# Splitting queries and keys into three bf16 terms ahead of the transposes, from the fifth batch on

### What does this kernel compute?

```python
x = x + _L0_xattn_ref(_layernorm(x), ctx_512, ctx_512)
x = x + _L0_ffn_ref(_layernorm(x), w_gate, w_up, w_down)

# _L0_xattn_ref
scores = jnp.einsum('bkgsd,bktd->bkgst', qh, kh) / scale   # D = 16, four query heads share a key head
weights = jax.nn.softmax(scores, axis=-1)
out = jnp.einsum('bkgst,bktd->bkgsd', weights, vh)

# _L0_ffn_ref
gate = _mx_linear(x, w_gate)            # einsum(_q_act(x), _q_w(w))
up = _mx_linear(x, w_up)
return _mx_linear(jax.nn.silu(gate) * up, w_down)
```

### What was edited?

For batches five to eight the terms are made before the transposes. ScalarE casts `qc` to bf16 (`qs[0]`), GpSimd subtracts that from `qc` in place, ScalarE casts the rest (`qs[1]`), GpSimd subtracts again and writes the third term (`qs[2]`); each is one instruction of 640 columns for each half of the rows. TensorE then transposes the 30 blocks in bf16, eight in each of three steps and six in a fourth, and ScalarE evacuates each step's blocks in one instruction. The steps of the transposes, counted from the batch's first step, are -11, -10, -7 and -6; they were -14, -11 and -10. The load of the next context is moved to follow the last subtraction. The first four batches stay as they were.

```diff
@@ -46,6 +46,9 @@
 MROWS = KROWS + 3
 QW = E + CTX
 Q_GROUPS = ((0, 2), (2, 4), (4, 5))
+SPLIT = 4
+BLOCKS = 3 * NC * (QW // P)
+T_STEPS = (-11, -10, -7, -6)
 BLK = 32
 EPS = 1e-5
 EXPONENT = 0x7F800000
...
@@ -151,6 +154,9 @@
         wq = [part(3 * CH + CH // 2 * i, CH // 2, BF16) for i in range(3)]
         late_x = xr[:, B - LATE:B].rearrange("p b c e -> p (b c e)")
         wnat = [late_x[:, CH * i:CH * i + CH] for i in range(2)] + [sb("wspare", [P, CH], F32)[:, :]]
+        qs = [[wnat[2][:, QW // 2 * c:QW // 2 * c + QW // 2].bitcast(BF16) for c in range(NC)],
+              [sb(f"qs{c}", [P, QW], BF16)[:, :] for c in range(NC)],
+              [part(first, QW // 2, BF16) for first in (1024, 3584)]]
         winv = [sb(f"winv{i}", [P, WB], F32) for i in range(2)]
         wexp = [sb(f"wexp{i}", [P, WB], F32) for i in range(3)]
         wmax = sb("wmax", [P, WB], F32)
...
@@ -296,13 +307,26 @@
 
         def q_group(s):
 
-            for b in range(B):
+            for b in range(SPLIT):
                 for group in range(3):
                     if b < len(DELAYS) and s == LAG_QT + KV * b + DELAYS[b] + group:
                         return 3 * b + group
                     if b >= len(DELAYS) and s == LAG_QT + KV * b + (0, 3, 4)[group]:
                         return 3 * b + group
             return None
+
+        def t_group(s):
+
+            for b in range(SPLIT, B):
+                for group, step in enumerate(T_STEPS):
+                    if s == KV * b + step:
+                        return 4 * (b - SPLIT) + group
+            return None
+
+        def split(s, lag):
+
+            b = batch(s, lag)
+            return b - SPLIT if b is not None and b >= SPLIT else None
 
         def tile(s, lag):
...
@@ -340,6 +364,9 @@
                 return [q, ("m", i)]
             if q is not None:
                 return [q, None]
+            i = t_group(s)
+            if i is not None:
+                return [("t", i), None]
             for half in range(2):
                 b = batch(s, LAG_OT[half])
                 if half == 1:
...
@@ -405,6 +432,11 @@
                     b = i // 3
                     sp.wait_ge(abank_read, a_read["q", 3 * b + 2])
                     sp.dma_start(q_scratch[b].rearrange("t (c r) s -> r (t c) s", r=P),
+                                 qTs[:, :, :, :].rearrange("r t c s -> r (t c) s")).then_inc(q_stored, 16)
+                i = t_group(s - 1)
+                if i is not None and i % 4 == 3:
+                    sp.wait_ge(abank_read, a_read["t", i])
+                    sp.dma_start(q_scratch[SPLIT + i // 4].rearrange("t (c r) s -> r (t c) s", r=P),
                                  qTs[:, :, :, :].rearrange("r t c s -> r (t c) s")).then_inc(q_stored, 16)
                 b = 0 if q_group(s - 1) == 2 else batch(s, LAG_LOW) or None
                 if b is not None:
...
@@ -559,6 +591,21 @@
                 second_scale(s)
                 restore_u(s)
                 restore_y(s)
+                for c in range(NC):
+                    n = split(s, -13 + c)
+                    if n is not None:
+                        pool.wait_ge(t_one, NC * n + c + 1)
+                        pool.wait_ge(va_set, NC * (n + SPLIT + 1))
+                        gp.tensor_tensor(qc[:, c], qc[:, c], qs[0][c], ALU.subtract).then_inc(t_rest, 1)
+                    n = split(s, -10 + c)
+                    if n is not None:
+                        pool.wait_ge(t_two, NC * n + c + 1)
+                        if n >= 1:
+                            pool.wait_ge(t_transposed, 4 * n)
+                        else:
+                            pool.wait_ge(w_sum, NCHUNK)
+                            pool.wait_ge(w_transposed, NCHUNK)
+                        gp.tensor_tensor(qs[2][c], qc[:, c], qs[1][c], ALU.subtract).then_inc(t_three, 1)
                 if s < LONE - 1:
                     add_down(stage(s, LAG_DOWN + 1))
                 b = first_stats(s)
...
@@ -636,6 +683,14 @@
                     act.wait_ge(m_transposed, use[1] + 1)
                     act.wait_ge(m_loaded, 48 * use[1])
                     sc.activation(mT[:, :], abank_bf[0:3 * HH, 0:S], ACT.Copy).then_inc(abank_read, 1)
+                if use and use[0] == "t":
+                    n, group = use[1] // 4, use[1] % 4
+                    act.wait_ge(t_transposed, use[1] + 1)
+                    if group == 0:
+                        act.wait_ge(q_stored, 16 * (n + SPLIT))
+                    first, end = 8 * group * P, min(8 * group + 8, BLOCKS) * P
+                    sc.activation(qTs[:, :, :, :].rearrange("p t q s -> p (t q s)")[:, first:end], abank_bf[:, 0:end - first],
+                                  ACT.Copy).then_inc(abank_read, 1)
 
             def copy_down(s):
...
@@ -746,10 +801,33 @@
                     q_term(uses[0], 2)
                 if not m_copy:
                     extra(uses[1])
+                n = split(s, -14)
+                if n is not None:
+                    act.wait_ge(ln_done, NC * (n + SPLIT + 1))
+                    act.wait_ge(ctx_loaded, 16 * (n + SPLIT + 1))
+                    if n >= 1:
+                        act.wait_ge(t_transposed, 4 * n)
+                    if n == 0:
+                        act.wait_ge(w_norm, NCHUNK)
+                        act.wait_ge(w_max, NCHUNK)
+                    for c in range(NC):
+                        sc.activation(qs[0][c], qc[:, c], ACT.Copy).then_inc(t_one, 1)
+                n = split(s, -11)
+                if n is not None:
+                    act.wait_ge(t_rest, NC * (n + 1))
+                    for c in range(NC):
+                        sc.activation(qs[1][c], qc[:, c], ACT.Copy).then_inc(t_two, 1)
+                n = split(s, -8)
+                if n is not None and n + SPLIT + 1 < B:
+                    act.wait_ge(t_three, NC * (n + 1))
+                    act.wait_ge(va_set, NC * (n + SPLIT + 1))
+                    act.dma_start(qc[:, :, E:QW], ctx[n + SPLIT + 1].rearrange("(c p) e -> p c e", p=P)).then_inc(ctx_loaded, 16)
                 b = early(s, LAG_LN)
                 if b is not None:
                     act.wait_ge(ln_shift, 2 * (b + 1))
-                    act.wait_ge(q_transposed, 3 * b)
+                    act.wait_ge(q_transposed, 3 * min(b, SPLIT))
+                    if b > SPLIT:
+                        act.wait_ge(t_three, NC * (b - SPLIT))
                     for c in range(NC):
                         sc.activation(qc[:, c, 0:E], xr[:, b, c], ACT.Identity, bias=shift[:, c:c + 1],
                                       scale=rstd[:, c:c + 1]).then_inc(ln_done, 1)
...
@@ -1105,6 +1183,17 @@
                             last = te.matmul(abank[:, at:at + P], qc[:, c, q * P:q * P + P], identf[:, :], is_transpose=True,
                                              start=(at == 0), stop=(q == end - 1 and c == NC - 1))
                     last.then_inc(q_transposed, 1)
+                if kind == "t":
+                    n, group = i // 4, i % 4
+                    blocks_of = range(8 * group, min(8 * group + 8, BLOCKS))
+                    last_term = blocks_of[-1] // (BLOCKS // 3)
+                    pe.wait_ge((t_one, t_two, t_three)[last_term], NC * (n + 1))
+                    pe.wait_ge(abank_read, a_read[use] - 1)
+                    for k in blocks_of:
+                        term, q, c = k // (BLOCKS // 3), k % (BLOCKS // 3) // NC, k % NC
+                        at = (k - 8 * group) * P
+                        last = te.transpose(abank_bf[:, at:at + P], qs[term][c][:, q * P:q * P + P], ident[:, :])
+                    last.then_inc(t_transposed, 1)
                 if kind == "m":
                     pe.wait_ge(n_three, i + 1)
                     pe.wait_ge(abank_read, a_read[use] - 1)
```

More of the change, by code:

```diff
@@ L202, in build @@
         minus_one = sem("minus_one")
+        t_one = sem("t_one")
+        t_rest = sem("t_rest")
+        t_two = sem("t_two")
+        t_three = sem("t_three")
+        t_transposed = sem("t_transposed")
         va_set = sem("va_set")
```

### Where does the old version spend its time?

How to read it: one execution, slowest core, us unless ns; L and a number is a source line. 1 busy time by engine, 2 the same in 40 slices (tenths; PEclk the granted TensorE clock), 3 DMA queues, 4 the chain that set the end, 5 groups by cost and what they waited for, 6 DMA issues and landing times.

```text
span 562.9 us, 10648 instructions
## 1 busy us (share of the span) xinstructions
PE 464.6 (83%) x3360; PEld 238.5 (42%) x3360; DVE 492.9 (88%) x980; ACT 364.9 (65%) x668; POOL 341.7 (61%) x396
## 2 busy tenths in 40 slices
PE   0425556676878999999999999999999999898795
PEld 0213333233333554555455555545554554443341
DVE  5999999999884999999999999999999998777763
ACT  7646626675866777786868687765766667674332
POOL 6888665665551356556655654565557555658874
PEclk9999555868896999999999999999999999999998
DMA  6498759491756091557169332905460500000000
GB/s 233 151 187 236 164 130 167 139 167 41 72 95 96 16 152 41 76 55 132 40 76 92 95 59 35 158 6 76 48 58 13 68 22 3 20 2 19 20 20 37
DMA packets 62263, 46.70 MB, mean 83 GB/s; under 512 B 4096, under 2 KB 52992, under 8 KB 62208
## 3 DMA queue, kind: packets, MB, share of 16 engines
q1 hardware_dynamic: 54800, 32.52, 37.8%
q10 hardware_dynamic: 7408, 13.50, 8.5%
HBM read 33.55 MB, written 12.06 MB: 81 GB/s over the span
## 4 chain that ended last, share of the span: by engine, by line
PE 30%; DVE 23%; issue 20%; POOL 15%; ACT 4%; DMA 2%; POOLq 0%; DVEq 0%; ACTq 0%
DVE nm L803 7%; POOL ffn L507 5%; PE wabs L1150 5%; PE wabs L1221 4%; PE scores L1089 4%; PE scores L1070 4%; PE up_ps L1207 4%; PE gate_ps L1172 3%; DVE ffn L856 3%; POOL ffn L478 3%; DMA xr<-in_L_ffn_w_up 2%; DVE ffn L848 2%; DVE wmax L779 2%; POOL ffn L486 2%; PE abank L1150 2%
## 5 line engine op out<-in xcount | busy, mean ns | idle before, releaser
L803 DVE TENSOR_REDUCE nm<-scores 128x2 f32<-128x512 f32 x256 | 173.4, 681 | 15.1 <-PE scores L1070 14.5
L604 ACT ACTIVATE pt<-scores 128x512 f32<-128x512 f32 x256 | 151.7, 598 | 44.9 <-PE scores L1089 43.0
L1070 PE MATMUL scores<-kT,qT 96*128 96x256 bf16 x512 | 106.1, 294 | 22.4 <-ACT pt L604 16.5
L478 POOL TENSOR_TENSOR ffn<-ffn,u_inv 128x512 fp8e4<-128x512 f32 x64 | 67.3, 1052 | 77.7 <-DVE u_inv L789 77.5
L1089 PE MATMUL scores<-qT,kT 99*128 99x512 bf16 x256 | 101.0, 398 | 3.6 <-DVE nm L803 3.5
L507 POOL TENSOR_TENSOR ffn<-ffn,u_exp 128x512 bf16<-128x512 fp8e4 x64 | 67.0, 1047 | 29.2 <-DVE ffn L870 27.0
L1070 PEld LDWEIGHTS scores<-kT,qT 96*128 96x128 bf16 x512 | 48.8, 103 | 76.4 <-ACT pt L604 29.1
L1221 PE MATMUL wabs<-wT,ffn 128*128 128x512 bf16 x256 | 67.6, 387 | 2.1 <-ACT ffn L674 2.1
L1207 PE MATMUL up_ps<-wT,ffn 128*128 128x512 bf16 x256 | 66.6, 383 | 1.5 <-DVE ffn L958 1.5
L1172 PE MATMUL gate_ps<-wT,ffn 128*128 128x512 bf16 x256 | 65.7, 378 | 0.0
L1150 PE MATMUL wabs<-pt,va 128*32 128x256 f32 x880 | 60.0, 390 | 4.0 <-ACT ffn L674 2.0
(11 more groups left out here) (93 smaller groups left out, 821.2 us busy)
## 6 DMA issues: line engine op xcount, KB each, us to landing
qT<-q_scratch SPq DMA_DIRECT2D x96, 128.0 KB, 5.8
q_scratch<-qTs SPq DMA_DIRECT2D x8, 960.0 KB, 5.8
xr<-in_x SPq DMA_DIRECT2D x8, 512.0 KB, 6.2
out<-xr SPq DMA_DIRECT2D x16, 256.0 KB, 2.3
xr<-in_L_ffn_w_gate ACTq DMA_DIRECT2D x6, 512.0 KB, 4.3
kT<-q_scratch SPq DMA_DIRECT2D x48, 64.0 KB, 6.0
xr<-in_L_ffn_w_up ACTq DMA_DIRECT2D x5, 512.0 KB, 4.7
xr<-in_L_ffn_w_down ACTq DMA_DIRECT2D x5, 512.0 KB, 5.7
```

Of the source, the lines that this page charges most:

```text
L478: gp.tensor_tensor(blocks(u8), blocks(u[v % 2]), spread(u_inv[:, :]), ALU.mult, saturate=False).then_inc(u8_done, 1)
L604: sc.activation(pt[g % 2][:, tc, hp * 512:hp * 512 + 512], s_bank["exp", 4 * g + n][:, :], ACT.Exp, scale=float(D) ** -0.5).then_inc(exp_d ...
L803: ve.tensor_reduce(nm[:, b % 2, c, h:h + 2], scores, AX.X, ALU.max, negate=True).then_inc(max_done, 1)
L1070: last = te.matmul(s_bank["max", 4 * g + n][:, j * S:j * S + S], qT[b % 2][0:KROWS, G * kv + 2 * hp + j, c * P:c * P + P], kT[b % 3][0:KRO ...
```

### What were the times without the change?

| | before |
|---|---|
| median of 3 runs | 564.96 us (563.89 to 566.97) |
| the profiled execution, its span | 564.83 us, 562.9 us |
| VectorE busy | 492.9 us (88%) |
| TensorE matmuls busy | 464.6 us (83%) |
| ScalarE busy | 364.9 us (65%) |
| GpSimd busy | 341.7 us (61%) |
| mean granted TensorE clock | 0.931 |

### What did the forecast say?

The prediction took VectorE to set the pace, with TensorE just under it. From 565 us it took 1 us of waits and 1.5 us in the first changed batch, and added 3.3 us for GpSimd: about 565.8 us, 561 to 571 at 8 in 10.

### Faster or slower?

Slower: a run takes 0.97% more time than it did.

With the change the kernel takes 571.63 us (median of 5 runs, 570.0 to 572.42) against 566.19 us (median of 5, 563.89 to 567.93) before: ratio 1.0097, 95% interval 1.0071 to 1.0122. It is slower by about 5.4 us, and the forecast range ended at 571 us.

What follows compares the result with a forecast made beforehand.

Steps and rivals of the forecast that it cites:

- VectorE is full: In the steady part VectorE sets the pace, waiting only 1.7 us for scores in 190 us; none of its instructions is changed.
- only its waits can be won: In the steady part the change wins at most VectorE's waits, about 0.3 us in each of three batches: 1 us.
- the larger evacuations and the casts carry no price of their own: Four larger evacuations and four ScalarE casts per batch were listed as added, with no term in the sum.
- GpSimd's subtractions cost 1.7 us per batch: Subtractions ahead of head additions delay VectorE's next step: 1.7 us per batch, half absorbed by waits, 3.3 us for four batches.
- TensorE's time stays about the same: Per batch, 30 bf16 transposes take about as much TensorE time as the removed ten f32 transposes and six subtracting matmuls.
- the first changed batch gains 1.5 us under the slow clock: Its first group, where TensorE at half clock is the limit, loses four transposes and two matmuls, 1.4 us at full clock.

### Why was the prediction wrong?

The main cause of the slowdown: ScalarE's larger evacuations of the terms hold up, in its in-order list, an evacuation that TensorE's sums over values wait for, and so the scores for VectorE. Steps are numbered from 0, eight to a batch, and last from VectorE's first row maxima to those of the next step, in one profiled execution of each kernel. Steps 18 to 51 took 219.62 us before and 224.93 us after; eight of them, every fourth from 22 to 50, lost 5.75 us. In steps 22, 30, 38 and 46 the evacuation of terms ahead of the awaited one takes 1.02 us where 0.38 us stood. In steps 26, 34 and 42 it takes 0.81 us where 0.60 us stood (in step 50 where none stood), and a third evacuation of 1.03 us, new in the step ahead, makes ScalarE come late into the step, in step 34 by 0.90 us.

Putting the evacuations of the eight steps behind the fourth exponential, with no work removed, took the kernel from 1.0097 times the kernel before (571.63 us beside 566.19 us) to 1.0031 times (566.50 us beside 564.95 us), and steps 18 to 51 to 221.74 us. Shortening all four evacuations to 64 columns in three of the four changed batches gave 1.0020 times (566.33 us beside 564.88 us); steps 30 to 51 took 142.38 us, against 147.37 us with the change and 142.67 us before it.

- That VectorE is full and none of its instructions changes held: it was busy 492.9 us before and 494.3 us after.
- That therefore only its waits can be won, about 1 us, failed. VectorE's visible waits for scores, 1.7 us in 190 us of the steady part, grew to 6.4 us. A nearly full engine has little to win but can lose as soon as its supplier comes late.
- That the larger evacuations and the casts carry no price of their own was the step that failed. The sum had no term for ScalarE, which was busy 65% of the span. For the casts this is right: cut to 16 columns, they gave back 0.06 of 4.70 us in the steps measured. For the evacuations it is wrong: in two steps of each changed batch they stand ahead of the evacuation of the normalised rows' transposes, and in step 34, whose timeline shows it, ScalarE has no gap from the first exponential to that evacuation. These steps lost 0.5 to 0.9 us each, 5.75 us in all. The third evacuation counts in the step behind it: with the other two moved back, step 34 took 6.57 us, and 6.04 us when the third was cut to 64 columns as well.
- That GpSimd's subtractions cost 1.7 us per batch, half of it absorbed, 3.3 us in all (half of 1.7 us, four times, is 3.4), failed by its size. The steps behind the last subtraction lost 0.56 us in all; cutting the subtractions to 16 columns gave back 0.39 us in three batches and left steps 30 and 34 at 7.80 and 7.16 us. The mechanism exists: VectorE's mask on 16 columns, 0.17 us elsewhere in the trace, took 0.90 us when it started during an addition on GpSimd, and ended with it. The Trainium skill, "SBUF — State Buffer", section "Who interferes with whom", states that GpSimd and a VectorE instruction in a two-port mode contend for a shared pair of ports, which the first to issue keeps for its whole instruction; the mask's 0.90 us agrees with that, though in which mode the mask runs the trace does not show. But no mask starts during one of the subtractions, and the head additions that they push make the next mask take 0.24 instead of 0.17 us, so that VectorE's statistics behind it start 0.16 us later in the step.
- That TensorE's time stays about the same held: its busy sum went from 464.6 to 462.6 us, and with the transposes replaced by one matmul per step in three batches steps 30 and 34 took 7.77 and 7.16 us, as long as with the transposes.
- That the first changed batch gains 1.5 us under the slow clock was right in kind and too large: that step (18) went from 7.95 to 6.97 us, 0.98 us. The granted clock in it differed too, 0.76 in place of 0.56. In two kernels with the changed instructions in that step, the one with the evacuations moved back and the one with the transposes replaced, the granted clock there was 0.51 and the step took 7.34 and 7.37 us. So the work taken away is worth about 0.6 us near half the clock, and the rest of the 0.98 us went with the higher clock. The step scatters beyond that: with the third evacuation cut as well it took 7.58 us at 0.60.

So the forecast of 565.8 us, about level, missed the 571.63 us, which lie outside its range of 561 to 571 us, and its loss was put down to the wrong engine. From step 18 to step 51 the parts add up: 5.75 us in the eight steps, 0.56 us behind the subtractions, less 0.98 us, is 5.33 us; the two traces differ by 5.31 us there, and the medians by 5.4 us.

The last part, from the first row maxima of the last such step (step 63) to the end, took 99.36 us in the trace before and 97.54 us after. That is not a gain of the change: the kernel with the change, the two evacuations moved back and the third cut took 99.39 us there. In these two traces the granted clock fell for about 3 us on the way (0.50 from 533.5 to 536.9 us before, 0.54 from 537.4 to 540.8 us in the other), and in the other six, of 97.38 to 98.45 us, it stood at 1.00 from 525 to 552 us. Why it fell there stays open.

### What carries over to other kernels?

Price an engine's work by where it stands in its in-order list, not by the engine's busy share: here an evacuation of 0.8 us on an engine that is 65% busy cost 0.25 us or less behind the step's last exponential and 0.6 us ahead of an evacuation that frees a shared PSUM bank. Work in one step can carry over into the next, as the third evacuation did. Before merging several short evacuations into a long one, look for the step's tightest chain through that engine, and place the long one behind it. When a trace is periodic, take the start of one instruction per step as a clock and subtract: the loss stands in a few steps, to a few hundredths of a microsecond, while totals scatter by a microsecond or two.

### What did the runs show that was not expected?

- From step 30 to step 51, steps with the same instructions repeat to about 0.04 us between the eight traces, while the part ahead of step 19 ended anywhere from 181.31 to 185.57 us and the last part took 97.38 to 99.39 us. The scatter of these executions comes from there.
- A GpSimd subtraction of 640 columns took 1.40 us, with an f32 or a bf16 result (the estimate had been 1.6 us).
- With its evacuations cut short, step 34 took 6.04 us, as long as steps 58 and 62, in which no queries and keys are split or transposed any more: the transposes, casts and subtractions then fit into gaps.
